# An alignment kernel on one core: the split of weights and context in turn, and narrower distance corrections

## The chip, the cores and the metric

The kernel runs on one core of a Trainium2 chip. The metric is the device time of one execution in microseconds (us); lower is better.

## The reference

Shapes: `x` and `ctx_1024` are (4, 512, 256), float32. One layer of two parts, each behind a layer norm and a tanh gate:

```python
x = x + tanh(g_xattn) * align(ctx_1024, layernorm(x))     # per batch b
x = x + tanh(g_ffn)   * experts(layernorm(x), ...)        # 16 experts, 256 tokens each, and a shared one

def align_one(small, large):            # small = context (512, 256), large = normed x (512, 256)
    D = sqrt(max(|small|^2 + |large|^2 - 2 small @ large.T, 0))
    R[i, j] = D[i, j] + min(R[i-1, j], R[i, j-1], R[i-1, j-1])   # time warping, row by row
    path = backtrack(R)                 # from the last corner; diagonal first, then up, then left
    return zeros.at[j on path].add(small[i on path])
```

## The kernel before

The program is a row of stages, each a block of five engine programs that ends in a barrier of all engines; the next stage starts when the last engine is done.

**`prepare_distances`** (0 to 37 us) norms x and makes the first of four quarters (`Q = 4`) of the squared distances. The warping is run from both ends at once (two sides), so a quarter is 64 rows of each half: 128 partitions are 2 sides x 64 rows, the 512 columns are those of D, and there are 4 matrices `b`, one per batch.

**`accumulate_costs`** (37 to 268 us) is the row loop. 128 lanes (4 batches x 2 sides x 16 blocks of 32 columns) do one row each in every step `t`, skewed by two steps from block to block; `STEPS` is 286. VectorE does in step t: the min of two neighbours of the row above (L463), then possibly an inserted instruction, then the scan that yields the row (L472), which waits for the min through the semaphore `chain`, then a shuffle (L455) that hands the block's last value to the next block. Steps form pieces of 16. TensorE and ScalarE follow piece by piece: `compare` (L625, L626) writes sign differences to the tile `pair`, ScalarE turns them into `signs` and `points` (L697, L705, L712), and in the same turn a distance matrix for a later quarter is made (`LATER`): TensorE multiplies (L66, L68), ScalarE writes `d2` (L78) and the inverse root `y` (L690).

What is inserted on VectorE between min and scan is of two kinds. `exits` (L490 a product, L498 a scan) runs in steps 110 to 173 and 222 to 285, one instruction a step, and starts when the `points` of all pieces of its run are there. `correct` calls `refine` (L85, L87, L89): one Newton step in three instructions per matrix, which turns d2 and y into `root`, the distance. The quarter is corrected from step `REFINE[q]` on, one instruction a step, so in 12 steps. Its first instruction for a matrix waits for y (`y_ready`) and for the stores of the quarter before, as `root` is one buffer. SyncE waits for a matrix to be corrected (`newton`), stores it to HBM (L101), and before piece 4q waits for all stores of quarter q and loads the skewed rows of the piece (L108) into one of four buffers; the scan of a piece's first step waits for that load. ScalarE's y of the next quarter waits for `newton` of the same matrix.

**`trace_path`** (268 to 311 us) is the look-up stage. On VectorE, a chain of 15 and 32 dependent look-ups (L785, L787; L791, L792) follows the path backwards; it needs VectorE alone. Beside it the first expert's weights (6 x 1024 columns) and the context (4 x 1024) are split into a high part in a reduced float32 form and a low part, the rest: ScalarE copies 1024 columns (L827, the high part), TensorE forms value minus high part in 512 columns of a PSUM bank (L817, L818), ScalarE copies the bank (L833, the low part). TensorE has four banks, so low part n+4 waits until low part n is read. Between all high and all low parts ScalarE computes the tanh of the gates (L829) and, to have its table in place for the next stage, a reciprocal root (L830); each is preceded by a table load.

**`align`** (from 311.5 us) spreads the path's spans with eight matmuls (L1089), ScalarE (`begin`, L921) and VectorE (`draw`, L1010) make the path matrices, and TensorE gathers the split context by them (`gather`, L1060). `begin` of the first matrix waits for two of the eight matmuls; `draw` of the third waits for the gather of the first. Behind it come routing and the experts.

The lines that set the order of the corrections:

```python
REFINE = {1: 30, 2: 92, 3: 156}
...
for q, begin in REFINE.items():
    if 0 <= t - begin < 3 * B:
        correct(q, t - begin)
```

## Time and profile before

| | before |
|---|---|
| median of 3 runs | 753.3 us (748.91 to 755.66) |
| the profiled execution: time | 749.29 us |
| its span, first to last instruction | 747.5 us |
| its mean granted TensorE clock | 0.923 |
| PE busy | 609.2 us (81%) |
| DVE busy | 606.0 us (81%) |
| ACT busy | 353.3 us (47%) |
| POOL busy | 112.4 us (15%) |

PE is TensorE's matmuls, PEld its weight loads, DVE VectorE, ACT ScalarE, POOL GpSimd, SP SyncE. The shares are means over stages with different limits; the stages that the change touches lie between 37 and 312 us. A granted clock of 1.00 is 2.4 GHz and one of 0.50 is 1.2 GHz. In a timeline the columns are: start in us, duration in us, engine, line, operation, output<-inputs, shapes, count of merged instructions, and in brackets the idle time before and what ended it.

### The profile page before, as it was taken

The page shows a single profiled execution, that of the slowest core. Times are in us where ns is not written, and L with a number is a line of the kernel's source. Part 1 is how long each engine was busy: PE and PEld are TensorE (multiplying, and loading weights), DVE is VectorE, ACT ScalarE, POOL GpSimd, SP SyncE. Part 2 cuts the span into 40 slices and gives each one's busy share as a digit, 9 for nine tenths or more (in the row PEclk, how much of TensorE's full clock was granted, in tenths as well). Part 3 has the DMA queues.
Part 4 walks back from the last instruction along what each step waited for, and adds up shares of the span by engine and source line. Part 5 has one row for each costly group of instructions (what it writes and reads, how often), then busy time and mean ns, then how long its engine had stood idle before and what let it go on. Part 6 is the DMA issues. An engine that isn't in the chain of part 4 may idle for free. (4 is left out here: it accounts for less than half of the span.)

```text
span 747.5 us, 10908 instructions
## 1 busy us (share of the span) xinstructions
PE 609.2 (81%) x3503; PEld 463.7 (62%) x3503; DVE 606.0 (81%) x2387; ACT 353.3 (47%) x570; POOL 112.4 (15%) x114
## 2 busy tenths in 40 slices
PE   5598887657677007887999899999999999999994
PEld 3363433312222003475466558999999999999994
DVE  7589999999899889696787525888888888888882
ACT  5653553513314017556100014766766666677661
POOL 3000000000000000100000102333333333333321
PEclk9878998977879557999999999999999999999998
DMA  8332324042000063010700006666666666666412
GB/s 277 63 51 59 55 45 69 0 89 38 8 6 0 0 251 123 14 45 27 262 20 23 29 29 236 204 211 206 206 205 205 206 216 224 229 227 231 116 21 22
DMA packets 65992, 85.06 MB, mean 114 GB/s; under 512 B 42670, under 2 KB 55086, under 8 KB 59406
## 3 DMA queue, kind: packets, MB, share of 16 engines
q1 hardware_dynamic: 59790, 75.70, 31.7%
q0 software_dynamic: 6144, 8.65, 5.9%
q8 instruction: 28, 0.46, 0.3%
q14 instruction: 30, 0.25, 0.1%
HBM read 70.63 MB, written 13.71 MB: 113 GB/s over the span
## 5 line engine op out<-in xcount | busy, mean ns | idle before, releaser
L1488 PE MATMUL gps<-xgT,wt 128*128 128x256 f32 x768 | 113.1, 283 | 1.7 <-PEq L1123 1.7
L1488 PE MATMUL ups<-xgT,wt 128*128 128x256 f32 x768 | 113.0, 283 | 0.0
L1488 PEld LDWEIGHTS gps<-xgT,wt 128*128 128x128 f32 x768 | 101.3, 192 | 2.0 <-issue 2.0
L1488 PEld LDWEIGHTS ups<-xgT,wt 128*128 128x128 f32 x768 | 101.4, 192 | 0.0
L1542 ACT ACTIVATE silE<-gps,bT 128x256 f32<-128x256 f32 x128 | 60.7, 474 | 81.4 <-PE gps L1488 80.8
L1495 PE MATMUL ops<-wt,hidE 128*128 128x256 f32 x768 | 98.2, 285 | 0.0
L1495 PEld LDWEIGHTS ops<-wt,hidE 128*128 128x128 f32 x768 | 94.0, 190 | 0.1
L1582 DVE SCALAR_TENSOR_TENSOR hidden_full<-ups,bT,silE 128x256 f32<-128x256 f32 x128 | 61.7, 482 | 31.0 <-PE ups L1488 22.1
L472 DVE TENSOR_TENSOR_SCAN rows<-upper,entry_ring,dist 128x33 f32<-128x33 f32 x286 | 79.9, 280 | 6.6 <-DMA dist<-distances 1.4
L1463 POOL DMA_INDIRECT out_x<-sout,ids x32 | 55.7, 1740 | 180.7 <-DVE sout L1602 175.8
L1114 POOL DMA_INDIRECT xg<-token_rows,ids x32 | 44.3, 1385 | 146.9 <-issue 120.0
L1569 DVE TENSOR_TENSOR wt<-wn,wt 128x1024 fp32r<-128x1024 f32 x48 | 58.1, 1224 | 6.4 <-ACT wt L1531 6.4
L697 ACT ACTIVATE signs<-pair 128x1024 f16<-128x1024 f32 (+2 forms) x19 | 18.5, 972 | 92.8 <-PE pair L626 85.3
L1338 PE MATMUL pR<-HT,swT 128*128 128x512 f32 x128 | 59.5, 602 | 1.2 <-DVE hid L1224 1.1
L463 DVE TENSOR_TENSOR upper<-rows 128x32 f32<-128x32 f32 x286 | 55.2, 193 | 0.5
L1569 DVE TENSOR_TENSOR wt<-raw,wt 128x1024 fp32r<-128x1024 f32 x42 | 50.9, 1226 | 4.9 <-ACT wt L1531 4.5
L625 PE MATMUL pair<-upper,ident 128*128 128x512 f32 (+2 forms) x38 | 25.2, 751 | 32.7 <-DVE rows L472 31.6
L1531 ACT ACTIVATE wt<-wn 128x1024 fp32r<-128x1024 f32 x48 | 49.5, 1049 | 0.0
L817 PE MATMUL pC<-wn,ident 128*128 128x512 f32 x24 | 16.2, 763 | 39.2 <-ACT wt L827 34.4
L1207 ACT ACTIVATE sil<-pR 128x512 f32<-128x512 f32 x16 | 9.6, 597 | 80.2 <-PE pR L1338 75.8
L626 PE MATMUL pair<-rows,minus_one 128*128 128x512 f32 (+2 forms) x76 | 45.9, 692 | 0.0
L1587 DVE TENSOR_TENSOR hidE<-hidden_full,hidE 128x512 fp32r<-128x512 f32 x64 | 43.7, 682 | 0.7 <-ACT hidE L1546 0.7
(294 smaller groups left out, 1033.8 us busy)
## 6 DMA issues: line engine op xcount, KB each, us to landing
wn<-w_experts SPq DMA_DIRECT2D x27, 1024.0 KB, 7.1
raw<-w_experts SPq DMA_DIRECT2D x21, 1024.0 KB, 7.1
distances<-root SPq DMA_DIRECT2D x32, 128.0 KB, 2.4
dist<-distances SPq DMA_DIRECT2D x16, 256.0 KB, 4.7
X<-x SPq DMA_DIRECT2D x4, 512.0 KB, 6.7
C<-in_C SPq DMA_DIRECT2D x1, 2048.0 KB, 14.1
token_rows<-wn SPq DMA_DIRECT2D x1, 2048.0 KB, 7.7
out_x<-sout SPq DMA_DIRECT2D x8, 256.0 KB, 2.1
```

The lines of the kernel that those rows point to most:

```text
L463: nc.vector.tensor_tensor(out=upper[:, t % RING, 1:ROW], in0=prev[:, 0:W], in1=prev[:, 1:W + 1], op=ALU.min).then_inc(chain, 1)
L472: nc.vector.tensor_tensor_scan(out=rows[:, slot(t), :], data0=upper[:, t % RING, :], data1=dist[:, i % DBUFS, length(i) - 1 - u, :], initi ...
L626: last = nc.tensor.matmul(turned(i), minus[:, :], two, start=False, stop=not late)
L1114: nc.gpsimd.indirect_dma_start(out=xg[:, f, :], out_offset=None, in_=h["hx"][:, :], in_offset=bass.IndirectOffsetOnAxis(ap=h["ids"][:, col ...
L1338: last = nc.tensor.matmul(bank[2 * v + m % 2][:, :], swT[:, v, kc, ft * P:(ft + 1) * P], HT[:, kc, tg * 512:(tg + 1) * 512], start=(kc == ...
L1463: nc.gpsimd.indirect_dma_start(out=out[:, :], out_offset=bass.IndirectOffsetOnAxis(ap=ids[:, E_ * f + e:E_ * f + e + 1], axis=0), in_=so[: ...
L1488: last = nc.tensor.matmul(ps[n % turn][:, :], wt[k][:, w, at:at + P], xgT[k][:, x, kc * CAP:(kc + 1) * CAP], start=(kc == 0 and i == 0), s ...
L1495: last = nc.tensor.matmul(ops[f][:, :], hid[:, x, ft, f * P:(f + 1) * P], wt[k][:, w, at:at + D], start=(ft == 0 and i == 0), stop=(ft == ...
L1531: nc.scalar.activation(wt[e % 2][:, 0, piece(i)], raw[e % 2][:, piece(i)], ACT.Copy).then_inc(w_high, 1)
L1542: nc.scalar.activation(sil[:, ft % 2, :], gps[ft % 2][:, :], ACT.Silu, bias=bT[:, 1, n:n + 1]).then_inc(s_ready, 1)
L1569: nc.vector.tensor_tensor(out=wt[e % 2][:, 1, piece(i)], in0=raw[e % 2][:, piece(i)], in1=wt[e % 2][:, 0, piece(i)].bitcast(F32), op=ALU.s ...
L1582: nc.vector.scalar_tensor_tensor(out=full[:, ft // 2 % 2, units(ft)], in0=ups[n % UPS][:, :], scalar=bT[:, 0, n:n + 1], in1=sil[:, ft % 2, :],
```

## The change

Two places. In the row loop, `refine` takes a range of columns. Quarter 1 is corrected in two parts of 256 columns, quarter 2 in four parts of 128, quarter 3 in one as before; each part takes a step of its own, so quarter 1 takes steps 18 to 41 (before 30 to 41), and quarter 2 steps 64 to 111 (before 92 to 103). `refined` counts the semaphore accordingly; only the first part of each of the three instructions waits. In the look-up stage, ScalarE does the two low parts of block m-2 right behind the high part of block m, and the tanh, the reciprocal root and their table loads come last. TensorE's program is the same, with the same waits.

```diff
-def refine(nc, h, step, b, done):
+def refine(nc, h, step, b, done, columns=slice(0, S)):
-    r, d, y = h["root"][:, b, :], h["d2"][:, b, :], h["y"][:, b, :]
+    r, d, y = h["root"][:, b, columns], h["d2"][:, b, columns], h["y"][:, b, columns]
...
-        REFINE = {1: 30, 2: 92, 3: 156}
+        REFINE = {1: 18, 2: 64, 3: 156}
+        PARTS = {1: 2, 2: 4, 3: 1}
+        refined = lambda q, b, step: 3 * B * sum(PARTS[i] for i in range(1, q)) + 3 * PARTS[q] * b + PARTS[q] * step if q else 0
...
-                        sp.wait_ge(newton, 3 * (B * (q - 1) + b + 1))
+                        sp.wait_ge(newton, refined(q, b, 3))
...
-                b, step = divmod(x, 3)
-                n = 3 * B * (q - 1)
-                if step == 0:
-                    dve.wait_ge(y_ready, B * (q - 1) + b + 1)
-                    if q > 1:
-                        dve.wait_ge(stored[q - 1], 16 * SIDES * B)
+                b, x = divmod(x, 3 * PARTS[q])
+                step, part = divmod(x, PARTS[q])
+                if part == 0:
+                    if step:
+                        dve.wait_ge(newton, refined(q, b, step))
                     else:
-                        dve.wait_ge(h["stored"][b], 16 * SIDES)
-                else:
-                    dve.wait_ge(newton, n + 3 * b + step)
-                refine(nc, h, step, b, newton)
+                        dve.wait_ge(y_ready, B * (q - 1) + b + 1)
+                        if q > 1:
+                            dve.wait_ge(stored[q - 1], 16 * SIDES * B)
+                        else:
+                            dve.wait_ge(h["stored"][b], 16 * SIDES)
+                refine(nc, h, step, b, newton, slice(part * S // PARTS[q], (part + 1) * S // PARTS[q]))
...
-                    if 0 <= t - begin < 3 * B:
+                    if 0 <= t - begin < 3 * B * PARTS[q]:
...
-                    act.wait_ge(newton, 3 * (n - B + 1))
+                    act.wait_ge(newton, refined(q - 1, b, 3))
...
-            for k, i in HIGHS:
+
+            def lows(m):
+                for n in range(2 * m, 2 * m + 2):
+                    k, i = LOWS[n]
+                    act.wait_ge(part_done, n + 1)
+                    nc.scalar.activation(SOURCES[k][2][:, low(i)], bank[n % len(bank)][:, :], ACT.Copy).then_inc(part_low, 1)
+
+            for m, (k, i) in enumerate(HIGHS):
                 if k == 1 and i == 0:
                     act.wait_ge(c_in, 16)
                 nc.scalar.activation(SOURCES[k][1][:, high(i)], SOURCES[k][0][:, high(i)], ACT.Copy).then_inc(part_high, 1)
+                if m >= 2:
+                    lows(m - 2)
+            for m in range(len(HIGHS) - 2, len(HIGHS)):
+                lows(m)
             act.wait_ge(g_in, 32)
...
-            for n, (k, i) in enumerate(LOWS):
-                act.wait_ge(part_done, n + 1)
-                nc.scalar.activation(SOURCES[k][2][:, low(i)], bank[n % len(bank)][:, :], ACT.Copy).then_inc(part_low, 1)
```

VectorE in the row loop before, from step 30 on, where quarter 1 begins (`upper` is the min's result, `rows` the scan's; the row loop's scan is printed as a SCALAR_TENSOR_TENSOR):

```order
L463 TENSOR_TENSOR upper<-rows 128x32 [waits chain]
L85 TENSOR_TENSOR root<-d,y 128x512 [waits stored0,y_readyB]
L472 SCALAR_TENSOR_TENSOR rows<-upper,entry_ring,dist 128x33 [waits chain]
L455 STREAM_SHUFFLE entry_ring<-rows 128x1
L463 TENSOR_TENSOR upper<-rows 128x32 [waits chain]
L87 SCALAR_TENSOR_TENSOR y<-root,y 128x512 [waits newtonB]
L472 SCALAR_TENSOR_TENSOR rows<-upper,entry_ring,dist 128x33 [waits chain]
L455 STREAM_SHUFFLE entry_ring<-rows 128x1
```

VectorE after the change, from step 18 on, where quarter 1 now begins:

```order
L465 TENSOR_TENSOR upper<-rows 128x32 [waits chain]
L85 TENSOR_TENSOR root<-d,y 128x256 [waits stored0,y_readyB]
L474 SCALAR_TENSOR_TENSOR rows<-upper,entry_ring,dist 128x33 [waits chain]
L457 STREAM_SHUFFLE entry_ring<-rows 128x1
L465 TENSOR_TENSOR upper<-rows 128x32 [waits chain]
L85 TENSOR_TENSOR root<-d,y 128x256
L474 SCALAR_TENSOR_TENSOR rows<-upper,entry_ring,dist 128x33 [waits chain]
L457 STREAM_SHUFFLE entry_ring<-rows 128x1
L465 TENSOR_TENSOR upper<-rows 128x32 [waits chain]
L87 SCALAR_TENSOR_TENSOR y<-root,y 128x256 [waits newtonB]
```

Each instruction of 512 columns has become two of 256 in two steps, and only the first of a pair waits for `y_readyB` or `newtonB`.

ScalarE in the look-up stage before, from its first high part to the end of the stage (`wn` and `C` are the sources, `pC` the banks, `wt` and `C_parts` the results):

```order
L827 ACTIVATE wt<-wn 128x1024 [waits w_inC]
L827 ACTIVATE wt<-wn 128x1024 x5
L827 ACTIVATE C_parts<-C 128x1024 [waits c_inC]
L827 ACTIVATE C_parts<-C 128x1024 x3
L829 ACT_TABLE_LOAD
L829 ACTIVATE tg<-g 128x2 [waits g_inC]
L830 ACT_TABLE_LOAD
L830 ACTIVATE warmC<-ident 128x2
L833 ACTIVATE wt<-pC 128x512 [waits part_done] x12
L833 ACTIVATE C_parts<-pC 128x512 [waits part_done] x8
```

ScalarE in the same place after the change, from the context's first high part to the end of the stage:

```order
L837 ACTIVATE C_parts<-C 128x1024 [waits c_inC]
L832 ACTIVATE wt<-pC 128x512 [waits part_done] x2
L837 ACTIVATE C_parts<-C 128x1024
L832 ACTIVATE wt<-pC 128x512 [waits part_done] x2
L837 ACTIVATE C_parts<-C 128x1024
L832 ACTIVATE C_parts<-pC 128x512 [waits part_done] x2
L837 ACTIVATE C_parts<-C 128x1024
L832 ACTIVATE C_parts<-pC 128x512 [waits part_done] x6
L843 ACT_TABLE_LOAD
L843 ACTIVATE tg<-g 128x2 [waits g_inC]
L844 ACT_TABLE_LOAD
L844 ACTIVATE warmC<-ident 128x2
```

The low parts (from `pC`) have moved between the high parts, and the two table loads have moved behind the last low part.

## Rows read from the trace of the kernel before

**Rows 1.** Windows by stage: busy us of PE, PEld, DVE, ACT, POOL; clock; DMA; GB/s.
```profile
40.00:238.00 198.00, 147.37 (x417) 66.75 (x417) 189.13 (x1312) 74.36 (x108) 0.00 (x0) 0.87 0.23 39
268.00:311.50 43.50, 26.50 (x60) 13.09 (x60) 37.15 (x164) 24.05 (x34) 0.32 (x2) 0.77 0.41 161
```

**Rows 2.** Timeline of VectorE, steps 29 to 31: start, duration, engine, line, tiles.
```profile
57.80 0.19 DVE L463 TENSOR_TENSOR upper<-rows 128x32 f32<-128x32 f32 x1
...
58.34 0.19 DVE L463 TENSOR_TENSOR upper<-rows 128x32 f32<-128x32 f32 x1
58.45 0.69 DVE L85 TENSOR_TENSOR root<-d,y 128x512 f32<-128x512 f32 x1
...
59.37 0.19 DVE L463 TENSOR_TENSOR upper<-rows 128x32 f32<-128x32 f32 x1
```

**Rows 3.** Groups by form, VectorE, 0 to 300 us: xcount | busy, mean ns | idle.
```profile
L463 DVE TENSOR_TENSOR upper<-rows 128x32 f32<-128x32 f32 x286 | 55.2, 193 | 0.5
...
L85 DVE TENSOR_TENSOR root<-d,y 128x512 f32<-128x512 f32 x16 | 11.0, 685 | 5.5 <-ACT y L218 5.5
...
L490 DVE TENSOR_TENSOR passed<-points,into 128x196 f16<-128x196 f16 x31 | 7.9, 254 | 0.0
```

**Rows 4.** Timeline of VectorE, steps 112, 114 and 115.
```profile
115.81 0.20 DVE L463 TENSOR_TENSOR upper<-rows 128x32 f32<-128x32 f32 x1
...
117.16 0.19 DVE L463 TENSOR_TENSOR upper<-rows 128x32 f32<-128x32 f32 x1
...
117.76 0.19 DVE L463 TENSOR_TENSOR upper<-rows 128x32 f32<-128x32 f32 x1
```

**Rows 5.** Timeline of VectorE, first instruction of step 96.
```profile
102.83 0.19 DVE L463 TENSOR_TENSOR upper<-rows 128x32 f32<-128x32 f32 x1
```

**Rows 6.** Timeline of ScalarE beside the steps.
```profile
47.97 0.72 ACT L690 ACTIVATE y<-d,tiny 128x512 f32<-128x512 f32 x1
...
103.38 0.72 ACT L690 ACTIVATE y<-d,tiny 128x512 f32<-128x512 f32 x1
...
109.01 0.69 ACT L712 ACTIVATE points<-pair,half 128x512 f16<-128x512 f32 x1 [0.27 <-PE pair L640]
```

**Rows 7.** Timeline of SyncE's issues behind the corrections of quarter 2.
```profile
113.73 13.09 SPq L108 DMA_DIRECT2D dist<-distances  x4
```

**Rows 8.** The page's part 6: KB each, median us from issue to landing.
```profile
dist<-distances SPq DMA_DIRECT2D x16, 256.0 KB, 4.7
```

**Rows 9.** Timeline of ScalarE in the look-up stage.
```profile
287.70 1.28 ACT L829 ACT_TABLE_LOAD   x1
...
290.61 2.04 ACT L833 ACTIVATE wt<-pC 128x512 fp32r<-128x512 f32 x4
...
310.72 0.60 ACT L833 ACTIVATE C_parts<-pC 128x512 fp32r<-128x512 f32 x1 [0.49 <-PE pC L818]
```

**Rows 10.** Timeline of TensorE in the look-up stage; in brackets the idle before.
```profile
285.20 1.02 PE L817 MATMUL pC<-wn,ident 128*128 128x512 f32 x2
...
291.33 2.05 PE L817 MATMUL pC<-wn,ident 128*128 128x512 f32 x2 [4.88 <-ACT wt L833]
...
308.34 1.02 PE L817 MATMUL pC<-C,ident 128*128 128x512 f32 x2
...
309.44 1.02 PE L817 MATMUL pC<-C,ident 128*128 128x512 f32 x2
```

**Rows 11.** Timeline of all engines: end of the look-ups, start of the next stage.
```profile
307.55 1.23 DVE L800 TENSOR_TENSOR alone<-span,own 128x1024 f16<-128x1024 f16 x1
...
311.62 1.89 PE L1089 MATMUL aD<-alone,select 128*128 128x512 f16 x8 [0.94 <-PEq L747]
...
312.32 2.42 ACT L921 ACTIVATE begun<-aD,row_id 128x512 f16<-128x512 f32 x4 [1.00 <-PE aD L1089]
...
315.89 7.22 PE L1060 MATMUL aD<-C_parts,path 128*128 128x256 f32 x58 [0.16 <-DVE path L1010]
...
322.46 2.08 DVE L1010 SCALAR_TENSOR_TENSOR path<-spanD,row_id,begun 128x512 fp32r<-128x512 f16 x3
```

## The prediction

> **What bounds the kernel now.** The windows by stage come first. In the row loop (40 to 238 us) VectorE is busy 189.1 of 198 us and TensorE 147.4, at a granted clock of 0.87; in the look-up stage (268 to 311.5 us) VectorE is busy 37.2 of 43.5 us, TensorE 26.5, ScalarE 24.1 [rows 1]. Stages end in a barrier of all engines, so what ends a stage is the engine that finishes last. Three readings follow.
>
> First, the step of the row loop in VectorE's timeline: 57.80 to 58.34 us is a bare step, about 0.55 us; 58.34 to 59.37 is a step with one correction, 1.03 us [rows 2]. The correction lasts 0.685 us [rows 3] and adds only 0.48. It is queued 0.11 us behind the min (58.45) and so uses time in which the scan would have waited for the min's result. So a part of the inserted instruction, 0.205 us, costs nothing.
>
> Second, the end of the look-up stage. VectorE's last instruction ends at 307.55 + 1.23 = 308.78 us; the next stage begins at 311.62 [rows 11], because ScalarE's last low part runs 310.72 to 311.32 [rows 9]. The split of the weights, not the look-ups, ends this stage, 2.54 us late.
>
> Third, why ScalarE is late. TensorE's fifth low part starts at 291.33 after 4.88 us idle for ScalarE, and its two passes take 2.05 us together; the same two take 1.02 later (308.34) [rows 10]. ScalarE meanwhile finished all high parts, loaded two tables (first at 287.70) and read its first low part at 290.61 [rows 9].
>
> **Corrections, quarters 1 and 2.** Twelve instructions of 512 columns become 24 of 256 (steps 18 to 41, before 30 to 41), and twelve become 48 of 128 (steps 64 to 111, before 92 to 103). Quarter 3 keeps its form. No row has the new widths in float32, so I take a line through two forms of the same operation: 32 columns 193 ns, 512 columns 685 ns [rows 3], 1.025 ns a column; this gives 423 ns for 256 and 291 ns for 128 columns, estimates.
>
> What does a short instruction cost in a step? The nearest row is `exits`' product, 254 ns [rows 3]: its step runs 117.16 to 117.76, 0.60 us [rows 4], so it adds 0.05 and 0.20 is hidden, as for the long one. With 0.205 us hidden each time, a part of 256 columns costs 0.218 us and a part of 128 costs 0.086.
> - Quarter 1: before 12 x 0.48 = 5.76 us; after 24 x 0.218 = 5.23. Gain 0.5.
> - Quarter 2: before 5.76; after 46 x 0.086 = 3.96, and steps 110 and 111 already carry an instruction of `exits` that has used the gap, so these two parts cost about 0.21 each: 4.4. Gain 1.4.
>
> Together 1.9 us. Bounds: if 128 columns cost nothing, as the 0.05 of 254 ns nearly allows, the gain is 5.9; if each part costs its whole occupancy, it turns into a loss (second rival). I stay at 1.9, as 291 ns lies much closer to the 254 ns row than to either end.
>
> **Waits that the corrections could meet.** Quarter 1 now starts at step 18, which is 11 steps before 57.80, thus 51.75 us; its first inverse root is there at 47.97 + 0.72 = 48.69 [rows 6]. By step 96 the new loop has left out 16 long corrections (12 + 4, 7.7 us) and added 24 and 32 parts (5.2 + 2.8), so step 96 moves from 102.83 [rows 5] to about 103.1. Quarter 2's last matrix is first touched at step 100, at 103.1 + 4 x 0.636 = 105.7; its inverse root ends at 103.38 + 0.72 = 104.1 [rows 6]. The margin is 1.6 us, and it is the thinnest of the four. `exits` begins in step 110, at 103.1 + 14 x 0.636 = 112.0, and needs points written at 109.01 + 0.69 = 109.7 [rows 6], or 0.3 later as piece 5 is complete that much later: 2 us of margin. Queued behind either wait on VectorE is the whole loop, so a miss costs its length.
>
> SyncE: quarter 2 is now complete just ahead of step 112, which moves from 115.81 [rows 4] to 113.9. Before, its last correction ended near 110.8 (step 96 plus seven steps of 1.03, and the instruction), and the load of piece 8 was issued at 113.73 [rows 7], 2.9 later. Now that is 116.8, and with 4.7 to land [rows 8] 121.5. Step 128 is 16 steps of at least 0.55 behind 113.9, so not before 122.7, and `exits` makes it later. No stall. Cover gone, the price would be the remainder one for one.
>
> The two later starts of `exits` wait for ScalarE's points of a piece that the row loop itself has just handed over, so whatever they stand there moves along and gives nothing back; TensorE's clock in that piece can change its length.
>
> **Weights and context split.** No work is added or removed: ScalarE still does 10 high parts, 20 low parts, two table loads. The low parts now follow from the third high part on, and the table loads come last. TensorE's four banks then come free in time: low part 4 (counted from 0) no longer waits until 291.33. From the fourth low part (number 3), which starts at 285.20, TensorE goes on at its later period, 309.44 - 308.34 = 1.10 us [rows 10]: 16 x 1.10 puts number 19 at 302.8, before 309.44. ScalarE's read of it ended 1.88 us after its start (311.32), now 304.7; the tail from the first table load to the first low part, 290.61 - 287.70 = 2.91 us [rows 9], makes 307.6. ScalarE keeps up: a low part's read is 2.04 / 4 = 0.51 us [rows 9]. VectorE's 308.78 ends later, by 1.2 us, and becomes what ends the stage. The barrier takes 311.62 - 311.32 = 0.30, so the next stage starts at 309.1: gain 2.5 us. More is not to be had, since the look-ups are a chain on VectorE alone.
>
> **What the idle TensorE costs.** It now stands idle from about 304 to 309.1, some 5 us. After 4.88 us of idleness the pair at 291.33 took twice the later one's time [rows 10], so the next stage will start at the lower of the two clock levels, 1.2 GHz. Its first eight matmuls took 1.89 us, and ScalarE started 0.70 us after the first of them, having waited for two [rows 11]. Eight in 1.89 is 0.22 us a matmul from start to start; at half the clock the first two give ScalarE its start about 0.4 us later. The gathers are 64 matmuls, 58 of them in 7.22 us; the third `draw` on VectorE, at 322.46, needs only the first 32 [rows 11]. Even at twice 0.125 us, those take 8 us from about 312.5, thus to 320.5, where that `draw` is due at 320.3. So 0.4 us is the price, up to 0.6 if the clock stays low throughout. Net gain of the stage: 2.1 us.
>
> Against this part, the Trainium skill's page "TensorE: Matmul & The Clock Gate", Part 1, says that an idle TensorE falls back to half its rate and regains it only by sustained activity. By that rule the handover just computed is not free: the stage gives 2.1 us with it and 2.5 without it. The trace agrees, at 291.33.
>
> **Sum.** -1.9 - 2.1 = -4.0 us. The profiled execution has a span of 747.5 us and a time of 749.29; it becomes 745.3. It is near the lower end of the three runs, whose median is 753.3, and 4.0 us below that median gives 749.3.
>
> **Rivals.**
> - *The corrections gain nothing* (y or points come late, since TensorE may hold the lower clock in pieces 2 to 5; a cold pair costs 1 us more [rows 10] against a margin of 1.6). For: the margin. Against: TensorE is nearly continuously busy there. Only the stage change stays: 753.3 - 2.1 = 751.2.
> - *Short parts are not hidden; slower.* Place: between min and scan of 72 steps. Each part would cost what it occupies, its time less 0.08 us, the overlap of two neighbours (the min lasts 0.19 and its successor starts 0.11 behind it [rows 2]): 24 x 0.343 + 48 x 0.211 = 18.4 us against 11.5, a loss of 6.9. With 2.1 from the stage, 753.3 + 4.8 = 758.1. It decides once the mean cost of a part passes (11.5 + 2.1) / 72 = 0.19 us. Against: 254 ns cost 0.05 [rows 3, 4].
> - *The split still ends its stage.* If TensorE stays at the lower level for twice as long, four more low parts cost 1.1 us extra each, and ScalarE ends at 312: no gain there, 753.3 - 1.9 = 751.4. Against: it was busy without a pause when the clock rose, and now has fewer pauses.
> - *Both give more* (128 columns nearly free, no loss at the handover): 5.9 + 2.5 = 8.4 at most, 744.9.
>
> The Trainium skill's "VectorE: DVE Perf Modes", section "The TRN2 errata — SBUF-src ops pay a fixed extra latency per instruction", says that many small tiles each pay a latency which one large tile pays once. It is the second rival's rule; its duration formula gives estimates of 424 and 291 ns, and by it alone the change would be slower, about 758. The trace agrees on the durations and not on the price, as the 254 ns row's 0.05 us shows.
>
> **How the numbers follow.** Forecast 0.60; corrections gain nothing 0.12; slower 0.06; the split still last 0.10; both give more 0.12. The forecast's own range is 746 to 752. The three runs before lie 6.7 us apart, so the range reaches from 743.5 to 755, which leaves out the second rival and the tail of the runs. About 1% (7.5 us) is what a measurement of this kernel can tell from no change. Faster by over 1% needs the last rival or lucky runs, 0.14; slower by over 1% the second rival or unlucky ones, 0.06; within 1%, 0.80.
>
> **What would show it.** Corrections of 256 columns near 0.42 us in steps of 0.77, of 128 columns near 0.29 in steps of 0.64; no idle time of VectorE ahead of a correction or of step 128; step 112 near 113.9 against 115.81 before; the look-up stage ended by VectorE, ScalarE's second table load before it; the first of the eight matmuls 2.5 us nearer to the stage's start, lasting twice as long together. The forecast is wrong if steps with parts last 0.75 us or more at 128 columns, or if ScalarE still ends the look-up stage.

## The result and the profile after

The changed kernel takes 747.1 us (median of 12 runs, 745.3 to 749.6), the kernel before, beside it on the same chips, 749.9 (median of 12, 748.9 to 755.7). The ratio is 0.9949, with an interval of 0.9928 to 0.9970: 3.8 us less, 2.2 to 5.4. The means of the same runs (750.8 and 746.9) lie 3.9 apart, the medians only 2.8, as some runs of the kernel before are long. Forecast were 4.0 us less. The profiled execution of the changed kernel has a time of 747.86 us and a span of 746.1, only 1.4 below the 747.5 of before, so this pair of traces holds something that took 2.6 of the forecast 4.0 back. Stage by stage, from the starts of the instructions that open each (all in us; the routing stage is the one that begins with `token_rows<-wn`):

```
stage                          before   after   change   forecast
start to step 0                 40.43   41.03    +0.60
row loop, steps 0 to 111        75.38   73.93    -1.45    -1.9
step 112 to look-up stage      151.92  151.79    -0.13     0
look-up stage with its barrier  43.85   41.30    -2.55    -2.5
stage of the gathers (next)     41.13   41.54    +0.41    +0.4
routing stage                  101.53  103.22    +1.69     0
rest                           293.31  293.31     0.00     0
```

**The steps.** The changed kernel's VectorE timeline, a piece of quarter 1 (256 columns) and one of quarter 2 (128 columns); start, duration, engine, line, tiles, in brackets the idle time before and what ended it:

```profile
57.47 0.19 DVE L465 TENSOR_TENSOR upper<-rows 128x32 f32<-128x32 f32 x1
57.58 0.42 DVE L85 TENSOR_TENSOR root<-d,y 128x256 f32<-128x256 f32 x1
...
58.23 0.19 DVE L465 TENSOR_TENSOR upper<-rows 128x32 f32<-128x32 f32 x1
...
95.85 0.19 DVE L465 TENSOR_TENSOR upper<-rows 128x32 f32<-128x32 f32 x1
95.96 0.28 DVE L89 SCALAR_TENSOR_TENSOR root<-y,root 128x128 f32<-128x128 f32 x1
...
97.73 0.19 DVE L465 TENSOR_TENSOR upper<-rows 128x32 f32<-128x32 f32 x1
98.39 0.29 DVE L85 TENSOR_TENSOR root<-d,y 128x128 f32<-128x128 f32 x1 [0.47 <-ACT y L693]
...
105.86 0.20 DVE L465 TENSOR_TENSOR upper<-rows 128x32 f32<-128x32 f32 x1
106.92 0.29 DVE L85 TENSOR_TENSOR root<-d,y 128x128 f32<-128x128 f32 x1 [0.86 <-ACT y L693]
...
114.96 0.19 DVE L465 TENSOR_TENSOR upper<-rows 128x32 f32<-128x32 f32 x1
```

Against [rows 2]: a step with 256 columns takes 58.23 - 57.47 = 0.76 us, one with 128 columns 0.627 (95.85 to 97.73 is three of them), a bare one 0.55. A part of 256 costs 0.21 and one of 128 costs 0.077, while they last 0.42 and 0.285. The reader is also to see the two brackets: VectorE stands 0.47 and 0.86 us idle for ScalarE's inverse root, 1.33 us in all. Step 112, the last row, begins at 114.96, before at 115.81 [rows 4].

**Why the roots were late.** ScalarE in the changed kernel, the last inverse root of quarter 2 [rows 6]:

```profile
106.17 0.72 ACT L693 ACTIVATE y<-d,tiny 128x512 f32<-128x512 f32 x1
```

It starts 2.79 us after the 103.38 of before, and so do the three ahead of it (80.57, 89.10 and 97.64, before 77.78, 86.31 and 94.85). Of this, 0.60 is the later start of step 0, which moves VectorE as well; the other 2.2 go with TensorE's granted clock. Windows of the changed kernel (columns as in [rows 1]; the clock is the figure behind the five busy times):

```profile
42.00:46.00 4.00, 4.00 (x7) 1.93 (x8) 3.32 (x25) 0.17 (x1) 0.00 (x0) 0.50 0.95 137
58.00:66.00 8.00, 7.68 (x19) 4.25 (x18) 8.00 (x55) 0.27 (x2) 0.00 (x0) 0.57 0.26 55
40.00:80.00 40.00, 36.67 (x130) 22.40 (x130) 37.34 (x264) 15.61 (x25) 0.00 (x0) 0.77 0.44 68
```

and of the kernel before:

```profile
42.00:46.00 4.00, 4.00 (x10) 1.93 (x10) 3.70 (x27) 0.03 (x1) 0.00 (x0) 0.55 0.86 132
58.00:66.00 8.00, 5.96 (x11) 2.40 (x12) 7.98 (x40) 1.75 (x3) 0.00 (x0) 0.79 0.23 48
40.00:80.00 40.00, 36.67 (x134) 20.74 (x134) 36.63 (x246) 16.47 (x27) 0.00 (x0) 0.84 0.40 66
```

Between 58 and 66 us it had 0.57 where before it had 0.79. That window alone does not decide, though: the kernel with the corrections alone, below, has 0.60 there and no wait. From 40 to 80 us the changed kernel's trace has 0.77, the lowest of all fourteen traces of this study; the other thirteen have 0.82 to 0.85. Four of these thirteen have the same corrections from the same steps, so the change does not bring the 0.77 about by itself. What does is not shown.

**The look-up stage.** ScalarE in the changed kernel at the stage's end [rows 9]:

```profile
302.66 0.60 ACT L832 ACTIVATE C_parts<-pC 128x512 fp32r<-128x512 f32 x1 [0.49 <-PE pC L821]
303.28 1.28 ACT L843 ACT_TABLE_LOAD   x1
...
304.78 1.28 ACT L844 ACT_TABLE_LOAD   x1
306.07 0.20 ACT L844 ACTIVATE warmC<-ident 128x2 f32<-128x2 f32 x1
309.20 2.42 ACT L932 ACTIVATE begun<-aD,row_id 128x512 f16<-128x512 f32 x4 [2.93 <-PE aD L1100]
```

VectorE there, the last look-up and, in the next stage, the third `draw` [rows 11]:

```profile
306.56 1.23 DVE L803 TENSOR_TENSOR alone<-span,own 128x1024 f16<-128x1024 f16 x1
...
319.34 2.74 DVE L1021 SCALAR_TENSOR_TENSOR path<-spanD,row_id,begun 128x512 fp32r<-128x512 f16 x4
```

and TensorE, from the fourth low part to the next stage's gathers [rows 10, 11]:

```profile
285.03 1.02 PE L820 MATMUL pC<-wn,ident 128*128 128x512 f32 x2
...
301.38 1.02 PE L820 MATMUL pC<-C,ident 128*128 128x512 f32 x2
...
308.09 3.16 PE L1100 MATMUL aD<-alone,select 128*128 128x512 f16 x8 [5.46 <-PEq L750]
...
312.78 7.21 PE L1071 MATMUL aD<-C_parts,path 128*128 128x256 f32 x58 [0.16 <-DVE path L1021]
```

ScalarE is done at 306.27, VectorE at 307.79; VectorE now ends the stage. SyncE's first issue of the next stage is at 308.05. TensorE has stood idle for 5.46 us, its eight selects take 3.16 us in place of 1.89, and ScalarE starts 1.11 us after the first of them, before 0.70: the 0.41 of the table. The third `draw`, 11.25 us after TensorE's first select, stood at 10.84 before; the difference is the same 0.41, and the gathers add nothing to it.

**The routing stage.** TensorE in the changed kernel, over the end of the stage of the gathers and the first group of the routing's gate and up matmuls:

```profile
343.71 2.86 PE L1093 MATMUL aD<-HT,wn 128*128 128x256 f32 x12 [0.53 <-ACT HT L948]
...
347.69 1.13 PE L1093 MATMUL aD<-HT,wn 128*128 128x256 f32 x4 [0.69 <-ACT HT L952]
349.64 0.41 PE L1341 MATMUL pR<-ident,score 128*128 128x128 f32 x2 [0.81 <-PEq L870]
351.28 0.39 PE L1374 MATMUL pR<-cnt,pm 128*128 128x3 f32 x2 [1.23 <-DVE junkR L1262]
351.52 4.52 PE L1349 MATMUL pR<-HT,swT 128*128 128x512 f32 x6
```

and the same place in the kernel before:

```profile
346.83 2.86 PE L1082 MATMUL aD<-HT,wn 128*128 128x256 f32 x12 [0.53 <-ACT HT L937]
...
350.81 1.13 PE L1082 MATMUL aD<-HT,wn 128*128 128x256 f32 x4 [0.69 <-ACT HT L941]
352.75 0.41 PE L1330 MATMUL pR<-ident,score 128*128 128x128 f32 x2 [0.81 <-PEq L859]
354.39 0.38 PE L1363 MATMUL pR<-cnt,pm 128*128 128x3 f32 x2 [1.23 <-DVE junkR L1251]
354.64 2.82 PE L1338 MATMUL pR<-HT,swT 128*128 128x512 f32 x6
```

Row for row the same work, the same gaps and the same durations, up to the last row: 4.52 us against 2.82, or 1.70, which is the stage's loss. Windows inside that group, of the changed kernel:

```profile
352.00:353.00 1.00, 1.00 (x2) 0.34 (x1) 0.93 (x5) 0.00 (x0) 0.00 (x0) 0.50 1.04 347
```

and of the kernel before:

```profile
355.00:356.00 1.00, 1.00 (x3) 0.38 (x2) 0.90 (x6) 0.00 (x0) 0.00 (x0) 1.00 1.04 346
```

The granted clock is 0.50 (the level of 1.2 GHz) in the one and 1.00 (2.4 GHz) in the other; over the 8 us ahead it was 1.00 in both.

### The profile page after: what moved, and what is told of

The parts are those of the page before. It is cut to its first block and busy times, and to the rows that moved or that the text cites. A ratio compares the mean times of both kernels' runs of the same rounds, so it can differ in the third digit from the quotient of the medians.

```text
span 746.1 us, 10956 instructions
## 1 busy us (share of the span) xinstructions
PE 612.1 (82%) x3503; PEld 466.2 (62%) x3503; DVE 605.3 (81%) x2435; ACT 353.4 (47%) x570; POOL 114.3 (15%) x114
## 5 line engine op out<-in xcount | busy, mean ns | idle before, releaser
L1125 POOL DMA_INDIRECT xg<-token_rows,ids x32 | 46.5, 1454 | 149.0 <-DVE ids L1331 112.9
L1349 PE MATMUL pR<-HT,swT 128*128 128x512 f32 x128 | 61.2, 617 | 1.2 <-DVE hid L1235 1.1
L1542 ACT ACTIVATE wt<-raw 128x1024 fp32r<-128x1024 f32 x42 | 43.3, 1048 | 0.0
```

Source lines behind the costliest of these rows:

```text
L1125: nc.gpsimd.indirect_dma_start(out=xg[:, f, :], out_offset=None, in_=h["hx"][:, :], in_offset=bass.IndirectOffsetOnAxis(ap=h["ids"][:, col ...
L1349: last = nc.tensor.matmul(bank[2 * v + m % 2][:, :], swT[:, v, kc, ft * P:(ft + 1) * P], HT[:, kc, tg * 512:(tg + 1) * 512], start=(kc == ...
L1542: nc.scalar.activation(wt[e % 2][:, 0, piece(i)], raw[e % 2][:, piece(i)], ACT.Copy).then_inc(w_high, 1)
```

## The experiments

The theory behind the first runs: corrections and split act each by itself, each part costs what it costs in its step, and what the split frees is charged back where TensorE enters a stage after a pause. The rivals: the waits for the inverse roots belong to the early start of quarter 2; the lower clock of the routing stage comes from the pause at the handover, or stands by itself. The stage lengths of every kernel's trace stand in this table, in us. "sum" is that of look-up, gathers and routing; the ratio is to runs of the kernel before in the same comparison.

```
kernel               steps 0-111  look-up  gathers  routing      sum      ratio (interval)
before                  75.38      43.85    41.13    101.53     186.51
changed                 73.93      41.30    41.54    103.22     186.06    0.9949 (0.9928-0.9970)
split_only              75.22      41.30    42.44    104.60     188.34    0.9993 (0.9971-1.0016)
corrections_only        73.02      44.21    41.38    101.53     187.12    0.9947 (0.9922-0.9971)
later_by_3              72.27      41.30    41.56    103.22     186.08    0.9945 (0.9926-0.9964)
two_a_step              75.64      41.30    42.68    104.72     188.70    one run, 752.8 us
busy_handover           72.70      41.30    41.12    103.22     185.64    0.9956 (0.9932-0.9980)
idle_handover           75.35      49.02    41.53    103.22     193.77    1.0084 (1.0053-1.0116)
busy_routing            72.49      41.29    41.52    101.53     184.34    0.9934 (0.9909-0.9958)
busy_later_by_3         72.19      41.31    41.11    103.21     185.63    0.9946 (0.9917-0.9975)
split_busy_routing      75.53      41.29    42.43    101.51     185.23    0.9980 (0.9965-0.9994)
before_busy_routing     75.27      43.66    41.12    101.51     186.29    1.0017 (1.0001-1.0033)
all_busy                72.58      41.30    41.32    101.50     184.12    0.9938 (0.9913-0.9963)
busy_routing_again      72.65      41.30    41.53    101.51     184.34    one run, 748.0 us
```

### split_only: the split without the corrections

```diff
-        REFINE = {1: 18, 2: 64, 3: 156}
-        PARTS = {1: 2, 2: 4, 3: 1}
+        REFINE = {1: 30, 2: 92, 3: 156}
+        PARTS = {1: 1, 2: 1, 3: 1}
```

> The split in turn alone, corrections as before (12 and 12 instructions of 512 columns from steps 30 and 92). My theory (the two parts are independent, and the split is worth 2.1 us): the row loop keeps its length (step 112 about 75.4 us behind step 0), the look-up stage ends with VectorE, the next stage starts 2.54 us nearer to the look-ups' start, the eight matmuls there run at the lower clock and give back 0.4 us, so 2.1 us less, ratio near 0.997. Rival (the gain came from the corrections alone, as ScalarE's order is hidden anyway): no gain, ratio 1.000. In either case the routing stage can be longer by 1.7 us if TensorE's granted clock is 0.50 at its start, since that happened in the changed kernel and not before.

The look-up stage gives its 2.55 us. But this trace pays 1.31 in the stage of the gathers and 3.07 in routing, and so is longer from look-up to experts than before, 188.34 against 186.51. Timed, the split alone is worth 0.5 us, anywhere between 2.2 less and 1.2 more; the 0.997 expected lies at its edge. The 1.31 are not the handover's alone. TensorE at the stage's start, and VectorE at the third `draw`:

```profile
308.90 3.57 PE L1100 MATMUL aD<-alone,select 128*128 128x512 f16 x8 [5.31 <-PEq L750]
312.28 9.09 PE L1071 MATMUL aD<-C_parts,path 128*128 128x256 f32 x64
...
320.15 1.41 DVE L1021 SCALAR_TENSOR_TENSOR path<-spanD,row_id,begun 128x512 fp32r<-128x512 f16 x2
```

The granted clock between 306 and 314 us is 0.63 there, 0.79 in the changed kernel and 1.00 before: the low level lasted past the eight selects and into the gathers. Yet the third `draw` comes 320.15 - 308.90 = 11.25 us behind the first select, as in the changed kernel, so the handover costs 0.4 here too. The other 0.9 us arise some 20 us later in the same stage, where 16 matmuls take 3.83 us in place of 2.90. TensorE there, and a window over it, in this kernel:

```profile
330.43 3.83 PE L1071 MATMUL aD<-C_parts,path 128*128 128x256 f32 x16
...
328.00:335.00 7.00, 6.68 (x27) 5.46 (x28) 6.49 (x21) 3.12 (x8) 0.00 (x0) 0.54 0.00 0
```

and in the changed kernel:

```profile
329.62 2.90 PE L1071 MATMUL aD<-C_parts,path 128*128 128x256 f32 x16
...
328.00:335.00 7.00, 6.91 (x38) 5.90 (x39) 6.49 (x21) 3.12 (x8) 0.00 (x0) 0.77 0.00 0
```

Every trace has a stretch at 0.50 here, without the change too. In split_only, split_busy_routing and two_a_step it is twice as long as in the others, and these three have the long stage (42.4 to 42.7 us). What makes it long is not shown.

### corrections_only: the corrections without the split

```diff
-                if m >= 2:
-                    lows(m - 2)
-            for m in range(len(HIGHS) - 2, len(HIGHS)):
-                lows(m)
...
+            for n, (k, i) in enumerate(LOWS):
+                act.wait_ge(part_done, n + 1)
+                nc.scalar.activation(SOURCES[k][2][:, low(i)], bank[n % len(bank)][:, :], ACT.Copy).then_inc(part_low, 1)
```

> The narrower corrections alone, the split as before. My theory: parts of 256 columns add 0.21 us to a step and parts of 128 add 0.08, which takes 0.7 and 1.8 us off the two quarters, and what the inverse roots of quarter 2 are late (1.3 us in the changed kernel) is taken off that; so 1.2 to 2.5 us less, ratio 0.997 to 0.998, and the look-up stage as long as before (43.6 us from ScalarE's first instruction to its last). Rival (splitting does not pay, only the earlier start does something): steps with a part of 128 columns last 0.75 us or more and the ratio is 1.000 or above.

The loop is 2.36 us shorter, with no wait for a root: here quarter 2's roots start at 78.58 to 104.19 us, 2.0 earlier than in the changed kernel's trace. (Its loop holds a wait of 1.8 us for the first load of distances, before 1.4; without that difference it would be 2.7 shorter, as the forecast's terms with the measured 0.21 and 0.077 give: 0.7 + 1.8 and a little.) The timed 4.0 us less (2.2 to 5.9) is more than the 1.2 to 2.5 expected, and as much as the full change measured. Its trace is longer at another place, between step 222 and the look-up stage (79.11 us, before 76.38), which is taken up below.

### later_by_3: quarter 2 from step 67 on

```diff
-        REFINE = {1: 18, 2: 64, 3: 156}
+        REFINE = {1: 18, 2: 67, 3: 156}
```

> The changed kernel with quarter 2's corrections from step 67 instead of 64. My theory (the waits of 0.47 and 0.86 us ahead of steps 88 and 100 are for ScalarE's inverse roots, which TensorE's lower clock at 42 to 46 and 58 to 66 us made late): each root is needed 1.9 us later, so no idle time ahead of a correction even if the roots come as late as in the changed kernel; three more parts fall into steps of exits and cost 0.13 us more each, 0.4 together. Where the roots are late it gains 0.9 us over the changed kernel, where they are not it loses 0.4. Rival (VectorE was held by something else, such as the stores of quarter 1): the waits move to steps 91 and 103 with the same length.

No idle time ahead of a correction, and 72.27 us for steps 0 to 111, of which the three parts now in steps 112 to 114 must be given back (0.6 us: those steps take 0.80, 0.94 and 0.79 for 0.62, 0.73 and 0.60). But the roots came early here by themselves, 103.68 for the last. Of the five traces in which quarter 2 starts at step 64 in single parts, only that of the changed kernel had the waits at all. So the three steps buy an insurance, not a gain: 0.9945 against 0.9949. The stores of quarter 1, the rival, are not what VectorE waited for, as the profile names the inverse root both times; no run here had late roots with the later start, so the insurance itself was not put to the test.

### two_a_step: two parts of 128 in one step, 24 steps

```diff
-                    if 0 <= t - begin < 3 * B * PARTS[q]:
-                        correct(q, t - begin)
+                    if 0 <= t - begin < 3 * B * PARTS[q] // EACH[q]:
+                        for x in range(EACH[q]):
+                            correct(q, EACH[q] * (t - begin) + x)
```

Quarter 2 starts at step 88 there, and `EACH` is 2 for it.

> The changed kernel with quarter 2's parts of 128 columns two to a step, 24 steps from step 88 on. My theory (a step hides 0.2 us of inserted work once, however many instructions it carries): a step lasts 0.55 + 0.08 + 0.21 = 0.84 us, 7.0 us of added time for the quarter where the changed kernel adds 3.7, and more than the 5.8 of whole instructions. Rival (each short instruction is cheap by itself, 0.08 us wherever it stands): a step lasts 0.71 us and the quarter adds 3.8.

Its VectorE, two steps:

```profile
96.55 0.19 DVE L466 TENSOR_TENSOR upper<-rows 128x32 f32<-128x32 f32 x1
96.66 0.49 DVE L85 TENSOR_TENSOR root<-d,y 128x128 f32<-128x128 f32 x2
...
97.37 0.20 DVE L466 TENSOR_TENSOR upper<-rows 128x32 f32<-128x32 f32 x1
```

A step takes 0.827 us (96.55 to 99.03 in three), 0.277 above a bare one, for two parts; one part alone in its step costs 0.077. The same 48 instructions cost 24 x 0.277 = 6.6 in pairs and 48 x 0.077 = 3.7 apart, 2.9 us; the loop is 75.64 against 72.5 to 73.0 in the traces without a wait. So what is hidden is a sum per step, 0.2 us, and not a share of each instruction.

### busy_handover: six more matmuls behind TensorE's last low part

```diff
+            pe.wait_ge(part_low, len(LOWS) - len(bank) + 1)
+            for _ in range(6):
+                nc.tensor.matmul(bank[0][:, :], h["ident"][:, :], SOURCES[1][0][:, low(0)], start=True, stop=True)
```

> The changed kernel with six further matmuls (512 columns, float32, 0.86 us each, results unused) behind TensorE's last low part, so that it is busy until the look-ups end. Theory (the pause of 5 us that the split in turn leaves on TensorE sets its clock's pattern: four of four looks with the split show a granted clock of 0.50 at the routing stage's start, none of two without it): the eight matmuls at the next stage's start run at 1.00, that stage takes 41.1 us instead of 41.5, the routing stage 101.5 instead of 103.2 up to the experts, together 2.1 us less than the changed kernel, ratio near 0.992. Rival (the clock at the routing stage follows from the instant alone): the handover gives 0.4 us and the routing stage still takes 103.2, ratio near 0.994.

TensorE there:

```profile
299.69 5.31 PE L824 MATMUL pC<-C,ident 128*128 128x512 f32 x12
305.34 1.89 PE L1103 MATMUL aD<-alone,select 128*128 128x512 f16 x8 [0.34 <-PEq L750]
```

(a float32 matmul shows as two records). The selects are back at 1.89 us and the stage of the gathers at 41.12: the 0.4 of the handover is the pause's. The routing stage stays at 103.22, though. The theory that the pause is also behind the lower clock in routing falls here. The timed 0.9956 can't be told from the changed kernel's 0.9949, since 0.4 us is a fifth of the interval's half width. The 0.992 of the theory is missed; the rival's 0.994 lies within the interval.

### idle_handover: the kernel before, with a pause

```diff
+            for i in range(5):
+                nc.scalar.activation(SOURCES[0][1][:, high(i)], SOURCES[0][0][:, high(i)], ACT.Copy)
```

> The kernel before with five further copies of 1024 columns on ScalarE (results as they were) at the end of the look-up stage, so that the stage ends 4.8 us later and TensorE is idle for 5.7 us ahead of the next. Theory (the pause on TensorE sets the pattern): the eight matmuls run at 0.50, the next stage takes 0.4 us or more longer than 41.1, and the routing stage 1.7 us or more longer than 101.5, so 7 us or more in all, ratio near 1.009. Rival (the pause is harmless, or the instant decides): 4.8 us and the 0.4 us of the handover, 5.2 us, routing 101.5, ratio 1.007.

Five more copies at the end of ScalarE's part of the look-up stage make that stage 5.2 us longer; TensorE is idle 5.65 us and its selects take 3.32. The stage of the gathers becomes 41.53, again 0.4 more, with nothing of the change in the kernel. Its routing stage is at 103.22 too, in the old order. The trace adds up to 7.3 us more by the experts (5.2 in the look-up stage, 0.4, 1.7), the timing to 6.3 (4.0 to 8.7).

### busy_routing: one more matmul in the routing stage

```diff
             last.then_inc(scT_done, 1)
+            nc.tensor.matmul(bank[7][:, :], ident[:, :], HT[:, 0, 0:512], start=True, stop=True)
```

> The changed kernel with one further matmul (512 columns, float32, result unused) at the start of the routing stage, in the 1.2 us in which TensorE waits for VectorE's first count. Theory (TensorE is too little occupied in the 5 us before, so that the clock falls right there): one matmul may be enough to keep 1.00, then the first group of six takes 2.8 us instead of 4.5 and the routing stage 101.5. Rival (what came before counts more, the pause 40 us earlier above all): the clock falls to 0.50 as before, the routing stage takes 103.2 or, as the extra matmul is then a slow one, up to 103.8.

TensorE there:

```profile
347.20 0.41 PE L1341 MATMUL pR<-ident,score 128*128 128x128 f32 x2 [0.81 <-PEq L870]
347.45 1.02 PE L1343 MATMUL pR<-HT,ident 128*128 128x512 f32 x2
348.84 0.38 PE L1375 MATMUL pR<-cnt,pm 128*128 128x3 f32 x2 [0.37 <-DVE junkR L1262]
349.09 2.82 PE L1350 MATMUL pR<-HT,swT 128*128 128x512 f32 x6
```

The new matmul fills most of the 1.23 us that TensorE waited for VectorE, and the group behind it takes 2.82 us again. The stage is at 101.53. Its ratio, 0.9934, is the lowest of the study, with an interval that overlaps that of the changed kernel.

### split_busy_routing and before_busy_routing: that matmul without the corrections, and without the change

The line is the same, put into the split-only kernel and into the kernel before.

> The split in turn alone, plus the one further matmul at the routing stage's start. My theory (the split is worth 2.1 us where the clock stays at 1.00 behind it; the split alone measured nothing because its routing stage began at 0.50): the routing stage takes 101.5 us up to the experts and not 104.6, and the ratio is 0.997 or below. Rival (the split is worth nothing in the timed runs): ratio 0.999 to 1.000, as the split alone.

> The kernel before plus the one further matmul at the routing stage's start. If the low clock there is brought on by the split, the kernel before has nothing to gain: ratio 1.000. If it falls on any kernel in a good share of executions (seven of ten looks so far, with and without a pause at the handover), the matmul gives the kernel before the mean of that: 0.5 to 1.5 us, ratio 0.998 to 0.999.

In the split-only kernel the routing stage goes from 104.60 to 101.51. Timed, its ratio moves from 0.9993 to 0.9980, now below 1 with its whole interval, though the two intervals overlap; the 0.997 expected is missed, if within the interval. In the kernel before, routing stays as it was (101.51) and the timing is 1.0017 (1.0001 to 1.0033), a little slower and not faster, which neither of the two expected cases had. Had its routing stage mostly been at the lower clock, 1.7 us or 0.23% would have come back, which the interval excludes; so it seems mostly to have the higher clock already. This is argued from the timing, as there are only two traces, and the wait that scatters (below) blurs it. The matmul itself costs at most 0.33%.

### busy_later_by_3, all_busy, busy_routing_again: the combinations

busy_later_by_3 is step 67 with the handover's filler, all_busy that with the routing matmul too, busy_routing_again is busy_routing once more.

> Six matmuls at the handover and quarter 2 from step 67, the version that should beat both kernels. If both theories hold: no wait ahead of a correction, no low clock at the two stage starts, 2 us less than the changed kernel, ratio 0.991 to 0.992. If the low clock at the routing stage follows from the instant: ratio 0.994.

> Everything together: the changed kernel, quarter 2 from step 67, six matmuls at the handover, one at the routing stage's start. By the sum of the parts 2.5 us (loop) + 2.5 us (look-up stage and handover) and a routing stage of 101.5 us: 5 us less than before and what the low clock costs before, ratio 0.992 to 0.993. Rival (the matmul in the routing stage only fell into a good execution): the routing stage takes 103.2 again, ratio 0.994 to 0.995.

> The changed kernel plus the one further matmul, a second look at the same kernel. If the matmul keeps the clock up, the first group of six takes 2.8 us and the routing stage 101.5 us, as in the first look; if that look was luck, 4.5 and 103.2.

By the trace all_busy has the shortest way from look-up to experts, 184.12 us. Its ratio, 0.9938, is the same as busy_routing's within either interval, and busy_later_by_3's 0.9946 is that of the changed kernel. Both ratios are a little above what was expected for them (0.992 to 0.993 for all_busy, 0.994 at most for busy_later_by_3), within their intervals. What single microseconds do in the traces can't be ranked by timing here, for a reason that busy_routing_again shows: identical in its row but for 0.2 us, it took 748.0 us where busy_routing's median is 745.7. Of the 4.2 us between the spans of the two traces (742.0 and 746.2), 3.5 arise between step 222 and the look-up stage, 75.97 against 79.45.

**Where the runs scatter.** The last `exits` waits for ScalarE's points. VectorE in the kernel before:

```profile
244.15 0.23 DVE L483 COPY into<-into 128x31 f16<-128x31 f16 x1 [1.47 <-ACT points L712]
```

and with the corrections alone:

```profile
244.97 0.23 DVE L485 COPY into<-into 128x31 f16<-128x31 f16 x1 [4.03 <-ACT points L715]
```

TensorE ahead of it, in the comparison of the pieces before the last, in the kernel before:

```profile
228.06 1.12 PE L625 MATMUL pair<-upper,ident 128*128 128x512 f32 x2 [1.91 <-DVE rows L472]
```

and with the corrections alone:

```profile
226.31 2.08 PE L628 MATMUL pair<-upper,ident 128*128 128x512 f32 x2 [3.53 <-DVE rows L474]
```

The wait is either 1.5 us (in six of the fourteen traces) or 3.1 to 4.4 (in eight). In the two shown, the granted clock from 224 to 232 us is 1.00 and 0.57. The kernel before has both, too: with the routing matmul, which comes a hundred microseconds later, its trace has a wait of 4.40. So up to 3 us of scatter belong to no edit, and a single pair of traces can't price an edit of 2 us by its span, only by its stages.

**What the matmul in the gap is shown to do.** The stretch at 0.50 in the stage of the gathers ends a certain time ahead of the routing stage's start, and this lead, read from the granted clock, differs from trace to trace. It is 16.6 to 17.2 us in before, corrections_only, before_busy_routing, all_busy and busy_routing_again: two without the matmul and three with it, and all five keep the clock in routing. It is 15.7 to 16.0 or 18.1 to 18.6 us in the other nine: the seven without the matmul all fall to 0.50, and the two with it, busy_routing (18.6) and split_busy_routing (16.0), do not. So three of the five traces with the matmul say nothing on it, as both traces with a lead like theirs and without the matmul kept the clock too. The two that do have near twins: busy_routing against the changed kernel (18.4), and split_busy_routing against split_only (both 16.0), 101.5 against 103.2 and 104.6 us. And busy_routing and busy_routing_again are one kernel with leads of 18.6 and 17.1, so a trace's side is not fixed by its kernel.

## Why the prediction came out right, and what it missed

Time, sign and range held: 0.9947 was forecast, 0.9949 measured. That the two agree to 0.2 us is partly luck: the corrections gave more than forecast, a stage that the forecast did not look at took time back in the trace, and the interval is 3.2 us wide. Point by point:

- **256 columns**: 0.42 us and steps of 0.76, forecast 0.423 and 0.77. Quarter 1 gave 24 x 0.21 = 5.0 for 5.76, 0.7 instead of 0.5.
- **128 columns**: 0.285 us and steps of 0.627, forecast 0.291 and 0.64. The parts cost 0.077, forecast 0.086; quarter 2 gave 1.8 instead of 1.4. Each part cost 4% and 10% less than forecast, and the two gains together came out 0.6 us higher. The fixed 0.205 us hidden in each step, on which they rest, is shown by two_a_step: halving the number of gaps cost 2.9 us.
- **The inverse roots**: this step failed in the profiled execution. "The margin is 1.6 us, and it is the thinnest of the four", and the sum charged nothing for it. VectorE waited 0.47 and 0.86 us, as the roots were 2.8 late, 2.2 of it with the lower clock that the rival named. The margin was thinner than forecast as well: in the four traces without waits it is 0.5 to 1.3 us, partly because the cheaper parts bring step 100 nearer. The rival had said that the corrections would then gain nothing; they still gained 1.45 in this trace. Without waits the loop gains 2.4 to 2.9 (corrections_only, busy_handover, busy_routing, busy_routing_again); four traces of five show no wait.
- **SyncE's loads**: no stall at step 128, as forecast.
- **The look-up stage**: 2.55 us, forecast 2.5; VectorE ends it, 1.5 us behind ScalarE, forecast 1.2. The table loads and their two activations took 2.99 us to their end, forecast 2.91 to the next read.
- **The handover**: 0.41 us, forecast 0.4, taken away by busy_handover and produced by idle_handover. Its upper end of 0.6 held too: in busy_routing and split_only the low level outlasts the selects, and the third `draw` is still 0.4 late. The 1.3 to 1.55 us by which the stage is longer in split_only, split_busy_routing and two_a_step come, beyond this 0.4, from the second low stretch, which the forecast does not have. The Trainium skill's page "TensorE: Matmul & The Clock Gate", Part 1, has the idle engine fall to half its rate until it has been kept busy; the trace agrees here, with 5.46 us idle ahead of 3.16 for 1.89.
- **The routing stage**: not in the prediction at all. "Net gain of the stage: 2.1 us" stopped at the gathers, and no term or rival looked at a stage further on. There the lower clock took 1.7 us in the changed kernel's trace and 3.1 in split_only's. Without the matmul in the gap, seven traces of nine have 103.2 us or more, the two at 101.53 being before and corrections_only; with it all five have 101.5, of which two bear on it, as said above.
- **The sum against its parts**: the corrections alone measured 4.0 us (forecast 1.9) and the split alone 0.5 (forecast 2.1), with intervals of some 2 us on either side. So the total was met while the shares may be off: by timing the corrections' is at least 2.2, and the split's 2.1 lies just inside its interval (2.2 less to 1.2 more). The split's 2.55 us in its stage are shown, and by the traces 0.45 of them are left at the experts in the changed kernel; with the clock held up in routing it is 2.17 (busy_routing), and with both fillers 2.39 (all_busy).

What stays open is what sets the lower clock in routing. The handover's pause is excluded, since busy_handover has none and still has 103.22. The order of ScalarE's parts is not needed for it, since idle_handover has the old one. The rows ahead of the group are alike in both kernels, as shown. What goes with it is the lead of the low stretch ahead, which differs between two traces of one kernel; so the rival that the instant decides, and not the edit, stands, and whether the changed kernel meets the low clock more often than the kernel before is not shown. That the matmul in the gap cures it is shown by two pairs of traces; by timing it is likely (0.9934 for 0.9949, intervals overlapping) and no more.

## What to carry to other kernels

In a loop whose steps each leave a small gap between dependent instructions, count gaps and not instructions: cut side work so that each gap takes one piece, as long as the extra fixed time of a piece is less than the gap hides. When an engine that ended a stage is relieved, follow TensorE's clock through every later stage that it bounds, not only over the next barrier, and look for a short wait there that one throwaway matmul can fill. Before crediting such a matmul, take traces in which the clock would have fallen without it, since here three of five would have kept it anyway. Price edits of one or two microseconds by stage lengths in several traces, since here a wait that no edit touched moved spans by 3 us.

## What the runs showed of the hardware

The same row of matmuls, with the same durations and gaps over the 8 us ahead, was granted 1.00 in one kernel and 0.50 in the other at the first dense group, and the first six matmuls took 2.82 or 4.52 us (5.47 in split_only and two_a_step). One matmul of 512 columns more, in a gap of 1.23 us, went with 1.00 in both traces (busy_routing, split_busy_routing) whose low stretch ahead lay where all seven traces without it fell to 0.50. After a pause of 5.3 to 5.5 us ahead of the stage of the gathers, its first eight matmuls took 3.16 us in the changed kernel and 3.57 in busy_routing in place of 1.89, and the stage was 0.4 us longer with either. And an instruction of VectorE of 0.285 us, put between two that depend on each other, added 0.077 us to their step, two of them 0.277: the second pays its full spacing of 0.2 us.
